# Attention score operands stacked in fp32r on two halves of the partitions, with one exponential and one maximum instruction over two PSUM banks

**Profile.** How to read it: one execution, slowest core, us unless ns; L and a number is a source line. 1 busy time by engine, 2 the same in 40 slices (tenths; PEclk the granted TensorE clock), 3 DMA queues, 4 the chain that set the end, 5 groups by cost and what they waited for, 6 DMA issues and landing times.

```text
span 227.3 us, 4251 instructions; the slowest of 8 cores (223.6 to 227.3 us)
## 1 busy us (share of the span) xinstructions
PE 199.4 (88%) x1573; PEld 135.3 (60%) x1574; DVE 144.4 (64%) x327; ACT 121.9 (54%) x261; POOL 62.4 (27%) x76
## 2 busy tenths in 40 slices
PE   7896595599999799899999999999998989999990
PEld 2552491476754344564467856459666755999870
DVE  3696368346776966888873598885495440258345
ACT  2246135324888887785554647567564688203110
POOL 2147417707366865550100000100000110012003
PEclk9999678576999999999699999999999999999998
DMA  6949968120018959749600000000000001000102
GB/s 103 277 116 125 240 133 131 13 71 1 1 44 130 221 89 116 82 73 150 107 1 3 0 2 4 0 4 0 1 3 1 3 0 49 0 0 4 46 0 92
DMA packets 16088, 13.86 MB, mean 61 GB/s; under 512 B 3666, under 2 KB 14867, under 8 KB 16003
## 3 DMA queue, kind: packets, MB, share of 16 engines
q1 hardware_dynamic: 15588, 12.09, 30.3%
q0 software_dynamic: 480, 1.51, 3.0%
HBM read 6.12 MB, written 1.05 MB: 32 GB/s over the span
## 4 chain that ended last, share of the span: by engine, by line
PE 63%; DVE 14%; DMA 8%; ACT 5%; issue 4%; SPq 2%; POOL 1%; DVEq 0%; ACTq 0%
PE work L1058 25%; PE ps_o L1058 13%; PE ps_s L1058 11%; PE ps_m L1058 11%; DVE mx L798 5%; DMA ks<-parts 5%; ACT pr L569 3%; DMA trig<-sinT 3%; PE work L1176 1%; DVE x L875 1%; ACT parts L562 1%; DVE xraw L926 1%; POOL rstd L523 1%; SPq L377 1%; DVE bn L860 1%
## 5 line engine op out<-in xcount | busy, mean ns | idle before, releaser
L798 DVE TENSOR_REDUCE mx<-ps_m 128x1 f32<-128x512 f32 x128 | 85.7, 687 | 44.4 <-PE ps_m L1058 43.1
L569 ACT ACTIVATE pr<-ps_s 128x512 f32<-128x512 f32 x128 | 74.7, 599 | 43.0 <-PE ps_s L1058 41.9
L1058 PE MATMUL ps_m<-ks,qs 96*128 96x512 bf16 x128 | 52.5, 411 | 12.3 <-DMA ks<-parts 9.2
L1058 PE MATMUL ps_s<-qs,ks 98*128 98x256 bf16 x256 | 50.7, 282 | 3.7 <-ACT pr L569 3.3
L523 POOL TENSOR_TENSOR rstd<-ve,mhalf 128x1 f32<-128x1 f32 x16 | 8.5, 550 | 113.6 <-DVE ve L870 113.6
L1058 PEld LDWEIGHTS ps_s<-qs,ks 98*128 98x128 bf16 x256 | 18.2, 100 | 24.2 <-ACT pr L569 11.7
L1058 PE MATMUL ps_o<-pr,vs 128*17 128x256 f32 x512 | 30.7, 380 | 0.0
L1058 PE MATMUL work<-xt,wqkv 128*128 128x512 f32 (+1 forms) x60 | 26.3, 503 | 2.0 <-ACT xt L562 1.4
L1058 PEld LDWEIGHTS ps_m<-ks,qs 96*128 96x128 bf16 x128 | 13.2, 103 | 20.7 <-issue 9.9
L1058 PEld LDWEIGHTS ps_o<-pr,vs 128*17 128x17 f32 x512 | 13.4, 97 | 14.3 <-issue 4.8
L1058 PE MATMUL work<-x1T,wenc 128*128 128x256 f32 x96 | 17.3, 307 | 0.0
(11 more groups left out here) (134 smaller groups left out, 250.7 us busy)
## 6 DMA issues: line engine op xcount, KB each, us to landing
ks<-parts SPq DMA_DIRECT2D x22, 128.0 KB, 4.9
qs<-parts SPq DMA_DIRECT2D x12, 128.0 KB, 5.0
qs<-parts SPq DMA_DIRECT2D x21, 64.0 KB, 2.7
xraw<-xT SPq DMA_DIRECT2D x4, 256.0 KB, 5.0
x<-x SPq DMA_DIRECT2D x1, 1024.0 KB, 7.6
out<-x SPq DMA_DIRECT2D x4, 256.0 KB, 2.2
turning<-wup SPq DMA_DIRECT2D x1, 520.0 KB
x<-encT POOLq DMA_DIRECT2D x1, 512.0 KB, 7.7
```

The costliest lines, as they stand in the source:

```text
L569: nc.scalar.activation(pr[:, i % PR_RING, k % 2, 2 * (k // 2):2 * (k // 2) + 2, :], ps_s[:, k % 2, :, :], ACT.Exp, scale=float(HD) ** -0.5 ...
L798: nc.vector.tensor_reduce(mx[:, h // HC, k % 2, h % HC:h % HC + 1], ps_m[:, k % 2, :], AX_X, ALU.max).then_inc(mx_st, 1)
L1058: return nc.tensor.matmul(dst, lhsT, rhs, start=first, stop=last, skip_group_check=True)
```

**Timings so far.**

| | before |
|---|---|
| time, median of 3 runs | 229.56 us (229.32 to 229.72) |
| the profiled execution's own time | 229.22 us |
| its span (slowest core; cores 223.6 to 227.3) | 227.3 us |
| TensorE matmul (PE) busy | 199.4 us, 88% |
| TensorE weight load (PEld) busy | 135.3 us, 60% |
| VectorE (DVE) busy | 144.4 us, 64% |
| ScalarE (ACT) busy | 121.9 us, 54% |
| GpSimd (POOL) busy | 62.4 us, 27% |
| chain that ended last | PE 63%, DVE 14%, DMA 8%, ACT 5% |

**Reference program.**

```python
B, S, E, H = 16, 512, 256, 16          # HD = 16
q = rope((x @ w_q.T).reshape(b, s, H, HD))
k = rope((x @ w_k.T).reshape(b, s, H, HD))
v = (x @ w_v.T).reshape(b, s, H, HD)
att = softmax(einsum('bqhd,bkhd->bhqk', q, k) / sqrt(HD))
y = einsum('bhqk,bkhd->bqhd', att, v).reshape(b, s, H * HD) @ w_o.T
x = layernorm(x + y)
base = x @ W_base + b_base
# per batch: top1 = argmin over 8 auto-encoders of mean((decode(relu(encode(x))) - x)**2)
x = layernorm(x + base + relu(x @ W_down[top1] + b_down[top1]) @ W_up[top1] + b_up[top1])
```

**Patch.** Each value is now split into two fp32r parts (hi, lo) and three part-products are stacked: 48 rows, 50 with the rows of the maximum. Even heads have theirs on partitions 0 to 63 and odd heads on 64 to 127, so `qs` and `ks` hold a pair of heads in one column range. Two units are issued together, on the two halves of the partitions: for `max_scores` and for `scores` the two heads of the pair go to the two banks. One exponential then reads both banks of `ps_s`, and one maximum reads both banks of `ps_m`. The third part and its instructions on ACT, DVE and POOL are gone. `values` is issued in two pieces of two chunks each instead of one of four; the start of the feed-forward steps (`ffn_at`) comes out at the same unit.

```diff
-KPARTS = ("hi", "hi", "mid", "hi", "lo", "mid")
-QPARTS = ("hi", "mid", "hi", "lo", "hi", "mid")
-PART = {"hi": 0, "mid": 1, "lo": 2}
+KPARTS = ("hi", "hi", "lo")
+QPARTS = ("hi", "lo", "hi")
+PART = {"hi": 0, "lo": 1}
...
+
+SIDES, SIDE = 2, P // 2
+assert STACK + MROWS <= SIDE
...
 LAG = 6
-VALUES_AT = {1: (0, 1, 2, 3)}
...
 UNITS = 4
+VALUES_AT = {2: (0, 1), 4: (2, 3)}
...
-ROWS, POOL_ROWS = range(len(KPARTS)), {0: (0, 2, 4), 1: (3, 5)}
+ROWS, POOL_ROWS = range(len(KPARTS) * SIDES), {0: (1, 3, 5), 1: (4, 5)}
...
-QK_READ, ROTATE, HIGH, MIDDLE = PIECES["qk"], PIECES["qk"] + 2, PIECES["qk"] + 7, PIECES["qk"] + 9
+QK_READ, ROTATE, HIGH = PIECES["qk"], PIECES["qk"] + 2, PIECES["qk"] + 7
 LAST = (B - 1, 1)
+FFN_LATER = 5
...
-    return UNITS * (2 * PAIRS * b + PAIRS * j + PAIRS + LAG + 1) + 1
+    return UNITS * (2 * PAIRS * b + PAIRS * j + PAIRS + LAG) + FFN_LATER
...
         rope, rem = turning[:, 0], turning[:, 1]
-        parts = sb("parts", [P, 2, 3, S], BF16)
-        qs = sb("qs", [STACK + MROWS, B, H, S], BF16)
-        ks = sb("ks", [STACK + MROWS, B, H, S], BF16)
-        one = sb("one", [MROWS, S], BF16)
+        parts = sb("parts", [P, 2, 2, S], F32R)
+        qs = sb("qs", [P, B, PAIRS, S], F32R)
+        ks = sb("ks", [P, B, PAIRS, S], F32R)
         mx = sb("mx", [P, 2, 2, HC])
-        mneg = sb("mneg", [HC, 2, MROWS, HALF], BF16)
+        mneg = sb("mneg", [HC, 2, MROWS, HALF], F32R)
...
         one_in = sem("one_in")
-        one_st = sem("one_st")
...
             dst, kind = ((qs, QPARTS), (ks, KPARTS))[which]
-            for part, ready, n in (("hi", part_st, 1), ("mid", part_st, 2), ("lo", left_st, 2)):
-                for t in rows:
+            for part, ready in (("hi", part_st), ("lo", left_st)):
+                for n in rows:
+                    t, r = divmod(n, SIDES)
                     if kind[t] == part:
-                        eng.wait_ge(ready[m], n)
-                        eng.dma_start(dst[HD * t:HD * (t + 1), b, HC * c:HC * (c + 1), tokens(m)],
-                                      parts[:, buf, PART[part], cols]).then_inc(done[m], 16)
+                        eng.wait_ge(ready[m], 1)
+                        eng.dma_start(dst[SIDE * r + HD * t:SIDE * r + HD * (t + 1), b, GROUP * c:GROUP * (c + 1),
+                                          tokens(m)].bitcast(F32), parts[r::SIDES, buf, PART[part], cols].bitcast(F32)
+                                      ).then_inc(done[m], 16)
...
                 was_emptied(sp, ("maxima", q))
-                for k in range(MROWS):
-                    sp.dma_start(qs[STACK + k:STACK + k + 1, b, HC * c:HC * (c + 1),
-                                    HALF * j:HALF * (j + 1)], mneg[:, q % 2, k, :]
-                                 ).then_inc(mrow_in[q], 16)
+                for r in range(SIDES):
+                    for k in range(MROWS):
+                        row = SIDE * r + STACK + k
+                        sp.dma_start(qs[row:row + 1, b, GROUP * c:GROUP * (c + 1), HALF * j:HALF * (j + 1)].bitcast(F32),
+                                     mneg[GROUP * r:GROUP * (r + 1), q % 2, k, :].bitcast(F32)).then_inc(mrow_in[q], 16)
...
                 for m in POOL_ROPE[-2:]:
-                    sp.wait_ge(left_st[m], 2)
+                    sp.wait_ge(left_st[m], 1)
...
-            sp.wait_ge(one_st, 1)
-            sp.dma_start(ks[STACK:STACK + MROWS, :, :, :].rearrange("p b h s -> p (b h) s"),
-                         one[:, :].unsqueeze(1).to_broadcast([MROWS, B * H, S])).then_inc(one_in, 16)
+            sp.wait_ge(set_dve, 2)
+            for r in range(SIDES):
+                sp.dma_start(ks[SIDE * r + STACK:SIDE * r + STACK + MROWS, :, :, :].rearrange(
+                    "p b h s -> p (b h) s").bitcast(F32),
+                             midT[R:R + MROWS, :].unsqueeze(1).to_broadcast([MROWS, B * PAIRS, S])
+                             ).then_inc(one_in, 16)
...
                 pool.wait_ge(part_st[m], 1)
-                nc.gpsimd.tensor_tensor(z, r, part[:, 0, :], ALU.subtract).then_inc(left_st[m], 1)
-                pool.wait_ge(part_st[m], 2)
-                nc.gpsimd.tensor_tensor(part[:, 2, :], z, part[:, 1, :], ALU.subtract).then_inc(left_st[m], 1)
+                nc.gpsimd.tensor_tensor(part[:, LO, :], r, part[:, HI, :].bitcast(F32),
+                                        ALU.subtract).then_inc(left_st[m], 1)
...
-                act.wait_ge(s_mm, UNITS * i + k + 1)
...
                     act.wait_ge(pv_mm, (i - PR_RING) // 2 + 1)
-                nc.scalar.activation(pr[:, i % PR_RING, k % 2, 2 * (k // 2):2 * (k // 2) + 2, :],
-                                     ps_s[:, k % 2, :, :], ACT.Exp,
-                                     scale=float(HD) ** -0.5).then_inc(exp_st, 1)
+                act.wait_ge(s_mm, UNITS * i + SIDES * (k + 1))
+                nc.scalar.activation(pr[:, i % PR_RING, :, 2 * k:2 * k + 2, :], ps_s[:, :, :, :], ACT.Exp,
+                                     scale=float(HD) ** -0.5).then_inc(exp_st, SIDES)
...
                     for k in BEFORE[m]:
-                        act.wait_ge(left_st[k], 2)
+                        act.wait_ge(left_st[k], 1)
...
-
-            def middle_part(m):
-                act.wait_ge(left_st[m], 1)
-                buf, cols = place(m)
-                copy(parts[:, buf, 1, cols], rem[:, buf, cols]).then_inc(part_st[m], 1)
...
             high_part(0)
-            middle_part(0)
...
             high_part(1)
-            middle_part(1)
...
                 store_qk(3, piece)
-            middle_part(2)
             for u in range(END):
-                if 0 <= u // UNITS - LAG < SLOTS:
-                    exp(u // UNITS - LAG, u % UNITS)
+                if u % SIDES == 0 and 0 <= u // UNITS - LAG < SLOTS:
+                    exp(u // UNITS - LAG, u % UNITS // SIDES)
                 for g in range(SLOTS // 2):
-                    if u == UNITS * (2 * g + LAG + 3):
+                    if u == UNITS * (2 * g + 1 + LAG) + max(VALUES_AT) + 1:
...
                         high_part(m)
-                    if u == at + 5:
-                        middle_part(m)
...
                         high_part(m)
-                    if u == QK_AT[m] + MIDDLE:
-                        middle_part(m)
...
                 buf, cols = place(m)
-                nc.vector.tensor_tensor(rem[:, buf, cols], rope[:, buf, cols], parts[:, buf, 0, cols],
+                nc.vector.tensor_tensor(parts[:, buf, LO, cols], rope[:, buf, cols],
+                                        parts[:, buf, HI, cols].bitcast(F32),
...
-            def low_part(m):
-                dve.wait_ge(part_st[m], 2)
-                buf, cols = place(m)
-                nc.vector.tensor_tensor(parts[:, buf, 2, cols], rem[:, buf, cols], parts[:, buf, 1, cols],
-                                        ALU.subtract).then_inc(left_st[m], 1)
...
                 b, j, p = slot(i)
-                dve.wait_ge(m_mm, UNITS * i + k + 1)
-                h = 2 * p + k // 2
-                nc.vector.tensor_reduce(mx[:, h // HC, k % 2, h % HC:h % HC + 1], ps_m[:, k % 2, :],
-                                        AX_X, ALU.max).then_inc(mx_st, 1)
+                dve.wait_ge(m_mm, UNITS * i + SIDES * (k + 1))
+                nc.vector.tensor_reduce(mx[:, p // GROUP, k, p % GROUP::GROUP], ps_m[:, :, :],
+                                        AX_X, ALU.max).then_inc(mx_st, SIDES)
...
             nc.vector.memset(ps_o[:, :], 0.0).then_inc(set_dve, 1)
-            nc.vector.memset(one[:, :], 1.0).then_inc(one_st, 1)
...
             turn(1, 1)
-            low_part(0)
...
             turn(2, 3)
-            low_part(1)
...
             for u in range(END):
-                if u < UNITS * SLOTS:
-                    maximum(u // UNITS, u % UNITS)
-                if u == 1:
-                    low_part(2)
+                if u % SIDES == 0 and u < UNITS * SLOTS:
+                    maximum(u // UNITS, u % UNITS // SIDES)
...
-            def scores(i, k):
+            def scores(i, k, r):
                 b, j, p = slot(i)
-                h = 2 * p + k % 2
-                if i == 0 and k == 0:
-                    pe.wait_ge(one_in, 16)
-                if p % GROUP == 0 and k == 0:
-                    pe.wait_ge(mrow_in[4 * b + 2 * j + p // GROUP], 16 * MROWS)
-                e = UNITS * i + k
-                if e >= 2:
-                    pe.wait_ge(exp_st, e - 1)
-                rows = slice(0, STACK + MROWS)
+                rows = slice(SIDE * r, SIDE * r + STACK + MROWS)
+                if (i, k, r) == (0, 0, 0):
+                    pe.wait_ge(one_in, 16 * SIDES)
+                if p % GROUP == 0 and (k, r) == (0, 0):
+                    pe.wait_ge(mrow_in[4 * b + 2 * j + p // GROUP], 16 * SIDES * MROWS)
+                e = UNITS * i + SIDES * k + r
+                if e >= SIDES:
+                    pe.wait_ge(exp_st, e - SIDES + 1)
                 for c in range(2):
```

(32 more changed lines are left out.)

**Predicted.** TensorE was taken to bound the attention, with the single buffer as new limit. 64 pairs gaining about 0.2 us each (12 to 13 us, some lost to waits) and 1 to 2 us at the front gave 217 us, range 207 to 228.

**After the run.** Change in run time: +18.3%.

The changed kernel takes 271.5 us where the kernel before takes 229.5: the ratio is 1.183, 95% interval 1.177 to 1.188. Its four timed executions took 268.8 to 281.4 us (median 275.8); the ratio and the 271.5 us rest on the two, 270.75 and 272.2 us, in which no die ran over 1% longer than the other at a lower clock. The profiled one, the fastest of them, took 268.78 us.

A forecast was written before the change was run, and what follows sets the result against it.

The forecast's parts named there:

- The wait for the single buffer: In attention, the next pair's `ps_m` matmuls wait for one maximum over both banks: 1.8 us, about 2.0 with other work.
- The maximum: DVE's one maximum over both banks of `ps_m`: estimated at 1.22 us, beginning 0.42 us after `ps_m` starts.
- the way to the other side: Slower case: halves do not overlap or lower load drops the clock; 0.1 us lost per pair, about 236 us; chance 0.16.
- Halves that run together would halve the stack matmuls: TensorE's stack matmuls in attention: 0.88 us for two units halves, so TensorE needs about 1.76 us instead of 2.2.
- fp32r streams 512 columns as fast as bf16: TensorE matmuls in attention: an fp32r matmul of 512 columns was claimed to stream as fast as bf16.
- The cheaper instructions on ACT and DVE: Merged exponentials and maxima in attention: exponentials near 1.5 us and the maximum at 1.22 us per pair of units.
- The shorter preparation of the parts: At the front, the third part's instructions ahead of the stack DMAs go: 1 to 2 us less.

**Why the prediction was wrong.**

The prediction was 217 us and faster; the kernel takes 271.5. Two causes make up the loss. One is the instruction over both PSUM banks: with one exponential and one maximum per bank again, and the rest of the change kept, the kernel took 249.2 us, 22 us less. The other is the lower clock that came with the matmuls over 48 and 50 rows: the mean granted clock fell from 0.949 to 0.846, and the old kernel with half of the rows in its score matmuls stood at 0.771 and took 294.4 us.

TensorE's time on a core can be split into idle time, what half speed added (half of every us in which it was busy at half speed), and the rest, its work at full pace. The kernel before has 28.0, 7.9 and 189.8 us of them in a span of 225.6 us. The changes against it, in us, means of the eight cores of the profiled executions:

| kernel | span | idle | added by half speed | work at full pace |
|---|---|---|---|---|
| the fused instructions and the paired issue alone | +18.5 | +15.2 | +5.7 | -2.4 |
| the halves, fp32r and the paired issue, one instruction per bank | +17.4 | +1.3 | +19.2 | -3.2 |
| the whole change | +35.8 | +18.2 | +28.1 | -10.6 |
| the old kernel, score matmuls over 48 and 50 rows | +62.1 | -8.4 | +55.6 | +14.9 |

That the first two rows add up to the third is arithmetic and no proof, as the paired issue is in both; it was not run by itself.

**The wait for the single buffer, the step that failed.** The prediction put the loop of two maximum matmuls and one maximum over two banks at 1.8 us, about 2.0 with other work, compared that with the 2.2 us which two units took on average, and so got a gain of 0.2 us a pair. The maximum was right (1.224 us). It starts 0.84 us after the first matmul, though, and not 0.42, since it needs both banks, and the second bank's matmul starts 0.34 us after the first. The loop is 2.12 us at full clock. The greater error is the comparison with the average, which hid that the pairs are uneven. On each core of the kernel before, 30 to 34 of the 63 distances from the start of one pair to the next were under 2.0 us, the shortest 1.16, and others 3 to 5, where other TensorE work lies between. The loop of a single buffer is a floor for every pair: the light ones are raised to it and the heavy ones stay. With the fused instructions and the paired issue alone, on the old bf16 stacks, no distance was under 1.98 us, TensorE waited 22.4 us for DVE, and the time went from 228.6 to 248.1 us at a clock of 0.93. In the changed kernel TensorE waited 24.5 us for DVE, and with one instruction per bank again 7.0.

**The clock, which stood in the prediction only as the way to the other side.** It was named ("the lower load drops the clock"), with 236 us for it or for halves that do not overlap, and slower had a chance of 0.16. In the sum the clock had no term. It was the other part of the loss: half speed added 28 us to TensorE's time by the table. The old kernel with its score matmuls over 48 and 50 rows in place of 96 and 98, the same instructions and columns otherwise, took 294.4 us instead of 228.6, and stood at 1.2 GHz between 60 and 80 us with TensorE busy for 20.00 of 20 us. That run also made the exponential's scale ten times smaller; the smaller scale without the fewer rows left the time at 229.3. The Trainium skill ("TensorE: Matmul & The Clock Gate", Part 1) says that the gate is set by how busy TensorE has been; here the clock fell although the records show TensorE busy without a gap, so the busy time of the records does not tell it. Waits alone did little: with 22.4 us of them, over 96 and 98 rows, the mean clock was 0.930.

**Halves that run together would halve the stack matmuls: right in kind, wrong in size.** A pair of units took 0.66 us at full clock, against 0.88 before and 1.14 with all matmuls on one half. So the halves overlap (1.14 to 0.66 is 1.7 times), but fp32r on few rows begins from more than the bf16 stacks cost, so 0.22 us a pair was saved and not 0.44. In the kernel with all of them on one half the first unit of a pair took 0.58 us, where a bf16 unit took 0.44. The Trainium skill ("TensorEngine Tiling (Array Packing)", Theoretical Speedup) gives up to 2x for a contraction of at most 64; by that figure 1.14 would have become an estimated 0.57. That fp32r streams 512 columns as fast as bf16 was right between matmuls over 96 and 128 rows; for 48 rows on one half it did not hold. Nor were the 14 us (64 x 0.22) kept. A term that the prediction put at nothing is the way from 128 rows to 48 and back: the matmul over 128 rows ahead of a pair took 0.33 us and not 0.24, and in the old kernel with fewer rows a unit with such a matmul between took 0.96 us and not 0.69. By the table TensorE's work at full pace fell by 3 us with one instruction per bank and by 11 in the changed kernel, and half speed added 19 and 28.

**The cheaper instructions on ACT and DVE** came as predicted (74.7 to 65.5 us, 85.7 to 78.3 us). No gain of time from them is seen: fused on the old stacks they came with 19 us more. The shorter preparation of the parts was not measured by itself.

**What stays open.** Which property of the fewer rows the clock goes by was not separated: the rows in use at a time, the work that they do, or the pauses at the changes between 48 and 128 rows, which the records may count as busy. Two halves of 48 rows overlapped had a mean clock of 0.877, one half alone 0.758, 96 rows 0.949. The price of the clock in the change has two estimates. The spread between cores (0.32 us for each us at half speed) gives 18 us and the table 28; the first may be too low, as the same scale, 0.37 in the old kernel with fewer rows, gives 40 us there where the table has 56. The table's is TensorE's own time, of which waits would have taken back some at full clock. No run changed the clock alone: two useless matmuls over 128 rows ahead of each pair lifted it to 0.907, but cost about 51 us themselves, and the kernel took 285.3 us.

**What to carry to other kernels.**

Before merging instructions over two PSUM banks that are filled in turn, write down the loop that remains: from the first matmul's start to the last one's data, then the merged instruction, then the release. Compare that with each stretch of the producer, not with their average: every stretch that is shorter is raised to the loop. In the kernel before, lifting the short pairs to 2.0 us adds up to 16 to 17 us. When matmuls become shorter in rows, do not take the clock of the old profile as given: rerun the old kernel with its rows cut, which is two lines, before building the new layout, and count how often the new layout goes from few rows to 128 and back.

**What the runs showed of the hardware.**

- Fewer rows moved the granted clock from 0.95 to 0.77 on average, when score matmuls used 48 and 50 rows in place of 96 and 98, although TensorE's records were fuller than before (273.4 us busy in a span of 292.5, where it was 199.4 in 227.3); the smaller exponential scale of that run left the clock at 0.952 when it was tried alone.
- A matmul over 128 rows between score matmuls cost more beside few rows: at full clock a unit of score matmuls with one of them took 0.96 us over 48 and 50 rows and 0.69 over 96 and 98; units in direct succession took 0.44 to 0.45 in both.
- Matmuls on partitions 0 to 63 and 64 to 127, issued in turn into different banks, overlap: 0.66 us for what takes 1.14 on one half.
- Two fp32r matmuls of 128 rows and 512 columns, put between waits and half-row matmuls, took 0.67 us from start to start of the next, where one of them between bf16 matmuls of 96 and 98 rows took 0.24 (0.46 less the 0.22 of `ps_m`).
